# The last LayerNorm of a decoder layer: normalised by ScalarE on the way out of PSUM instead of by VectorE in place

## What was changed

Moments from the bank, one scaled copy.

VectorE's `ys` now reads the PSUM bank. GpSimd makes, beside `rstd`, `-mean` and the offset `-mean * rstd`. ScalarE's `ye` comes after that: it writes `bank * rstd + offset` into `y`, which is stored as it is, and only then is the bank given back. VectorE's in-place pass is gone. In the loop `ye` is listed later than before, between the exponentials: `ye.0` ahead of `exps.4.0`, and `ye.1` to `ye.3` between the two halves `exps.n.0` and `exps.n.1`. The tables of the last two bodies are reordered in the same way.

```diff
--- before.py
+++ after.py
@@ -718,23 +718,23 @@
     SCHEDULE = """
         pT.0.0 pT.0.1 xq.3 norm.1 qe.3 ranks pT.0.2 scores.2 x1T.0 wo.0 gate_exp exps.2.0 wa.0 wo.1 exps.2.1 wa.1 split.0
         pT.1.0 pT.1.1 wo.2 norm.2 weigh x1T.1 pT.1.2 x2.0 scores.3 x1T.2 wa.2 wo.3 x2.1 exps.3.0 inv.0 pv.0 wa.3 exps.3.1 om.0 oT.0
-        pT.2.0 pT.2.1 yv.0 norm.3 hT.0 pT.2.2 x2.2 scores.4 x1T.3 yw.0 ye.0 xq.0 x2.3 exps.4.0 qe.0 exps.4.1 split.1
-        pT.3.0 pT.3.1 yv.1 norm.4 ys.0 hT.1 pT.3.2 scores.5 x2T.0 yw.1 ye.1 y.0 inv.1 pv.1 exps.5.0 exps.5.1 om.1 oT.1
-        pT.4.0 pT.4.1 yv.2 norm.5 ys.1 hT.2 pT.4.2 scores.6 x2T.1 yw.2 ye.2 y.1 gate.0 exps.6.0 ga.0 exps.6.1
-        pT.5.0 pT.5.1 yv.3 norm.6 ys.2 hT.3 pT.5.2 scores.7 x2T.2 yw.3 ye.3 y.2 inv.2 pv.2 exps.7.0 exps.7.1 om.2 oT.2 split.2
-        pT.6.0 pT.6.1 gate.1 norm.7 ys.3 x2T.3 ga.1 pT.6.2 scores.0 xq.1 qe.1 y.3 gate.2 exps.0.0 ga.2 exps.0.1 split.3
+        pT.2.0 pT.2.1 yv.0 norm.3 hT.0 pT.2.2 x2.2 scores.4 x1T.3 yw.0 ys.0 xq.0 x2.3 ye.0 exps.4.0 qe.0 y.0 exps.4.1 split.1
+        pT.3.0 pT.3.1 yv.1 norm.4 hT.1 pT.3.2 scores.5 x2T.0 yw.1 ys.1 inv.1 pv.1 exps.5.0 ye.1 exps.5.1 y.1 om.1 oT.1
+        pT.4.0 pT.4.1 yv.2 norm.5 hT.2 pT.4.2 scores.6 x2T.1 yw.2 ys.2 gate.0 exps.6.0 ga.0 ye.2 exps.6.1 y.2
+        pT.5.0 pT.5.1 yv.3 norm.6 hT.3 pT.5.2 scores.7 x2T.2 yw.3 ys.3 inv.2 pv.2 exps.7.0 ye.3 exps.7.1 y.3 om.2 oT.2 split.2
+        pT.6.0 pT.6.1 gate.1 norm.7 x2T.3 ga.1 pT.6.2 scores.0 xq.1 qe.1 gate.2 exps.0.0 ga.2 exps.0.1 split.3
         pT.7.0 pT.7.1 gate.3 norm.0 ga.3 pT.7.2 scores.1 tanh xq.2 moments exps.1.0 silu qe.2 inv.3 pv.3 exps.1.1 om.3 oT.3
     """
 
...
...
@@ -1039,8 +1042,14 @@
                         pool.wait_ge(spread_y_ready, f * T + t + 1)
                         pool.tensor_tensor(rstd_y[:, k:k + 1], spread_y[:, k:k + 1], minus_half[:, 0:1],
                                            ALU.pow).then_inc(rstd_y_ready, 1)
+                        pool.tensor_tensor(minus_y[:, k:k + 1], mo_y[:, k, 0:1], minus_one[:], ALU.mult) \
+                            .then_inc(minus_y_ready, 1)
+                        pool.wait_ge(rstd_y_ready, f * T + t + 1)
+                        pool.wait_ge(minus_y_ready, f * T + t + 1)
+                        pool.tensor_tensor(offset_y[:, k:k + 1], minus_y[:, k:k + 1], rstd_y[:, k:k + 1], ALU.mult) \
+                            .then_inc(offset_y_ready, 1)
                     elif what == "y":
-                        pool.wait_ge(y_ready, f * T + t + 1)
+                        pool.wait_ge(y_in, f * T + t + 1)
                         pool.sem_inc(passed, 1)
                         pool.dma_start(out_d[bass.ds(f * T + t, 1)].rearrange("a p n -> p (a n)"),
                                        y[t % 2][:]).then_inc(stored[t % 2], 16)
@@ -1269,16 +1278,19 @@
                         act.activation(qT[:, at, :], bank[:], ACT.Copy).then_inc(mm_free[k], 1)
                         product_out(act, kind, i, "xq", at)
                         act.sem_inc(q_out, 1)
-                    elif what == "ye" and kind in APART:
-                        act.wait_ge(y_full, (f - (G - 2)) * T + at + 1)
+                    elif what == "ye":
+                        act.wait_ge(offset_y_ready, f * T + at + 1)
                         act.wait_ge(stored[at % 2], 16 * (f * (T // 2) + at // 2) + 16)
-                        act.activation(y[at % 2][:], scores[:, at, :], ACT.Copy).then_inc(y_in, 1)
-                    elif what == "ye":
-                        k, bank = mm_ready("yv", at)
-                        act.wait_ge(stored[at % 2], 16 * (f * (T // 2) + at // 2) + 16)
-                        act.activation(y[at % 2][:], bank[:], ACT.Copy).then_inc(mm_free[k], 1)
-                        product_out(act, kind, i, "yv", at)
-                        act.sem_inc(y_in, 1)
+                        k = at % 2
+                        bank = scores[:, at, :] if kind in APART else mmp[use("mm", kind, i, "yv", at)[0]][:]
+                        ins = act.activation(y[k][:], bank, ACT.Identity, bias=offset_y[:, k:k + 1],
+                                             scale=rstd_y[:, k:k + 1])
+                        if kind in APART:
+                            ins.then_inc(y_in, 1)
+                        else:
+                            ins.then_inc(mm_free[use("mm", kind, i, "yv", at)[0]], 1)
+                            product_out(act, kind, i, "yv", at)
+                            act.sem_inc(y_in, 1)
                     elif what == "split":
                         if whole[at] is ready[2]:
                             act.wait_ge(identity_added, C)
@@ -1320,9 +1332,6 @@
                     k, n = use("mm", kind, i, *key)
                     dve.wait_ge(mm_full, n + 1)
                     return k, mmp[k]
-
-                def layernorm(out, moments, rstd):
-                    return dve.tensor_scalar(out, out, moments, rstd, ALU.subtract, ALU.mult)
 
                 def masked_scores(n):
 
@@ -1438,15 +1447,15 @@
                         half_w[:].unsqueeze(3).broadcast_to([P, T, E, INNER]), ALU.mult).then_inc(hid_ready, 1)
 
                 def mixture_moments(t):
-                    dve.wait_ge(y_in, f * T + t + 1)
-                    dve.sem_inc(passed, 1)
-                    chain_f.link(dve.bn_stats(stats[:], y[t % 2][:]), f)
+                    if kind in APART:
+                        dve.wait_ge(y_full, (f - (G - 2)) * T + t + 1)
+                        dve.wait_ge(mo_y_ready, f * T + t)
+                        bank = scores[:, t, :]
+                    else:
+                        bank = mm_ready("yv", t)[1][:]
+                    chain_f.link(dve.bn_stats(stats[:], bank), f)
                     dve.sem_inc(passed, 1)
                     dve.bn_aggr(mo_y[:, t % 2, :], stats[:]).then_inc(mo_y_ready, 1)
-
-                def finish_y(t):
-                    dve.wait_ge(rstd_y_ready, f * T + t + 1)
-                    layernorm(y[t % 2][:], mo_y[:, t % 2, 0:1], rstd_y[:, t % 2:t % 2 + 1]).then_inc(y_ready, 1)
 
                 for what, *numbers in PLANS[kind]:
                     at = numbers[0] if numbers else 0
@@ -1479,8 +1488,6 @@
                         low(hT[at % 2][1][:], hT[at % 2][0][:, 0:2, :], 2, what, at)
                     elif what == "ys":
                         mixture_moments(at)
-                    elif what == "y":
-                        finish_y(at)
                     elif what == "x1T":
                         low(x1T[1][:, :, at * P:(at + 1) * P], x1T[0][:, :, at * P:(at + 1) * P], C, what, at)
                 if m is not None:
```

More of the change, by code:

```diff
@@ L731, in post_part @@
             yv.0 yv.1 wo.0 ranks gate_exp wo.1 wa.0 yv.2 weigh wo.2 wa.1 x2.0 wo.3 wa.2 x2.1 yv.3 wa.3 x2.2 hT.0 x2T.0 x2.3 yw.0 x2T.1 gate.0
-            hT.1 ye.0 ga.0 ys.0 x2T.2 gate.1 yw.1 y.0 ga.1 ye.1 x2T.3 hT.2 gate.2 ys.1 ga.2 hT.3 gate.3 ga.3 yw.2 ye.2 yw.3 y.1 moments
-            tanh silu ys.2 ye.3 y.2 ys.3 y.3
+            hT.1 ys.0 ga.0 ye.0 x2T.2 gate.1 yw.1 y.0 ga.1 ys.1 ye.1 x2T.3 hT.2 gate.2 y.1 ga.2 hT.3 gate.3 ga.3 yw.2 yw.3 moments
+            tanh ys.2 silu ye.2 y.2 ys.3 ye.3 y.3
         """,
         "F": """
-            yv.0 yv.1 ranks gate_exp yv.2 weigh yv.3 hT.0 hT.1 yw.0 ye.0 yw.1 ye.1 ys.0 hT.2 hT.3 yw.2 y.0 ye.2 ys.1 yw.3 y.1
-            ys.2 ye.3 y.2 ys.3 y.3
+            yv.0 yv.1 ranks gate_exp yv.2 weigh yv.3 hT.0 hT.1 yw.0 ys.0 yw.1 ye.0 ys.1 hT.2 ye.1 hT.3 yw.2 y.0 ys.2 yw.3 y.1
+            ye.2 ys.3 y.2 ye.3 y.3
         """,
@@ L852, in post_part @@
         rstd_y = sb("rstd_y", [P, 2])
+        minus_y = sb("minus_y", [P, 2])
+        offset_y = sb("offset_y", [P, 2])
         square = sb("square", [P, E * PV])
@@ L917, in post_part @@
         rstd_y_ready = sem("rstd_y_ready")
-        y_ready = sem("y_ready")
+        minus_y_ready = sem("minus_y_ready")
+        offset_y_ready = sem("offset_y_ready")
         stored = [sem(f"stored{i}") for i in range(2)]
```

## The computation

```python
def _layernorm(x, axis=-1, eps=1e-05):
    m = jnp.mean(x, axis=axis, keepdims=True)
    v = jnp.var(x, axis=axis, keepdims=True)
    return (x - m) / jnp.sqrt(v + eps)

# x is [4, 2048, 512] float32
x = _layernorm(x + attention(x))                  # causal, ALiBi, one head
x = _layernorm(x + cross_attention(ctx, x))       # 16 heads, 154 context rows
x = _layernorm(x + mixture(x))                    # the rows of this study
# mixture: V = x Wv + bv; two of 8 experts by rank; V + sum over experts of w_e * (silu(V W1_e) W2_e)
```

## Where the time went without the edit

| what | value |
| --- | --- |
| time, median of 3 runs | 2745.98 us (2736.84 to 2746.66) |
| the profiled execution: its time, its span | 2748.4 us, 2746.9 us |
| TensorE busy over the span, mean granted clock | 94%, 0.981 |
| VectorE, ScalarE, GpSimd busy over the span | 49%, 45%, 24% |
| 1600 to 2600 us, loop of `post_part`: TensorE, ScalarE, VectorE, GpSimd busy | 933.8, 666.0, 618.8, 383.5 us of 1000 |
| ScalarE copy of a bank to `y` (line 1279) | 56 times, median 597 ns |
| ScalarE copy of an SBUF row with scale and bias (line 1259) | 812 ns |

### Its profile

One profiled execution on the slowest core, in us unless ns is written; L12 is line 12 of the kernel. 1 busy time (PEld: TensorE's weight loads), 2 busy tenths in 40 slices (PEclk: granted clock), 3 DMA queues, 4 the chain that ended last, 5 costly groups with the idle time before them and its releaser, 6 DMA issues.

```text
span 2746.9 us, 46627 instructions
## 1 busy us (share of the span) xinstructions
PE 2572.7 (94%) x14504; PEld 2029.9 (74%) x14504; DVE 1340.7 (49%) x4703; ACT 1230.3 (45%) x3555; POOL 666.1 (24%) x1142
## 2 busy tenths in 40 slices
PE   8999999999999999999678999999999999999997
PEld 4778878888878888888456777777777777767776
DVE  1443334333433344333356565665666656666655
ACT  1222222222222223222577676666666667666652
POOL 2110001100110001100123333344333433334343
PEclk9999999999999999999789999999999999999999
DMA  4210011101111012002111111111101111112101
GB/s 141 96 50 32 24 49 60 39 24 35 63 50 31 24 51 62 29 30 93 53 45 45 45 52 31 52 55 49 52 31 52 60 45 52 31 52 60 33 28 39
DMA packets 59861, 133.44 MB, mean 49 GB/s; under 512 B 7586, under 2 KB 10787, under 8 KB 59684
## 3 DMA queue, kind: packets, MB, share of 16 engines
q1 hardware_dynamic: 43172, 77.01, 9.2%
q0 software_dynamic: 16512, 54.38, 5.8%
HBM read 93.78 MB, written 37.59 MB: 48 GB/s over the span
## 4 chain that ended last, share of the span: by engine, by line
PE 29%; DVE 9%; ACT 7%; issue 5%; POOL 1%; DVEq 0%; DMA 0%; ACTq 0%; SPq 0%; POOLq 0%
PE p_mmp L56 6%; PE p_mmp L57 6%; PE p_mmp L58 6%; ACT post_probs L1251 4%; PE p_trp L1094 3%; DVE post_probs L1336 2%; PE p_trp L1142 2%; PE p_mmp L1166 2%; PE p_mmp L1164 2%; PE p_scores L1129 1%; ACT post_hT_hi L1218 1%; DVE post_x1T_lo L1315 1%; PE p_trp L1153 1%; DVE post_hT_lo L1315 1%; DVE post_x L1358 1%
## 5 line engine op out<-in xcount | busy, mean ns | idle before, releaser
L1251 ACT ACTIVATE post_probs<-post_probs,post_shift 128x154 f32<-128x154 f32 x1024 | 418.6, 411 | 103.3 <-DVE post_shift L1339 95.2
L591 ACT ACTIVATE attn_pT_hi<-a_trp 128x512 fp32r<-128x512 f32 (+3 forms) x160 | 85.1, 532 | 555.7 <-PE a_trp L518 555.7
L1336 DVE CUSTOM_DVE_ANT_0 post_probs<-p_scores,post_mask_row 128x154 f32<-128x154 f32 x1024 | 253.5, 313 | 44.9 <-PE p_scores L1129 36.2
L56 PE MATMUL scores<-attn_xT_hi,attn_qT_lo 128*128 128x512 f32 (+3 forms) x640 | 232.0, 363 | 8.8 <-issue 5.0
L58 PE MATMUL scores<-attn_xT_hi,attn_qT_hi 128*128 128x512 f32 (+3 forms) x640 | 232.1, 363 | 0.0
L57 PE MATMUL scores<-attn_xT_lo,attn_qT_hi 128*128 128x512 f32 (+3 forms) x640 | 232.0, 362 | 0.0
L56 PE MATMUL a_mmp<-attn_v_hi,attn_pT_lo 128*128 128x512 f32 x544 | 222.5, 409 | 1.8 <-DVE attn_pT_lo L658 1.8
L58 PE MATMUL a_mmp<-attn_v_hi,attn_pT_hi 128*128 128x512 f32 x544 | 213.3, 392 | 0.0
L57 PE MATMUL a_mmp<-attn_v_lo,attn_pT_hi 128*128 128x512 f32 x544 | 212.5, 391 | 0.0
L666 DVE CUSTOM_DVE_ANT_0 attn_probs<-scores,attn_alibi 128x512 f32<-128x512 f32 (+3 forms) x160 | 97.9, 612 | 232.6 <-PE scores L58 226.9
L1251 ACT ACTIVATION_READ_ACCUMULATOR post_probs<-post_probs,post_shift 128x1 f32 x1024 | 192.2, 188 | 0.0
(11 more groups left out here) (244 smaller groups left out, 6473.9 us busy)
## 6 DMA issues: line engine op xcount, KB each, us to landing
attn_x_in<-xT_tiles_in SPq DMA_DIRECT2D x64, 256.0 KB, 2.7
attn_res<-x_rows_in POOLq DMA_DIRECT2D x64, 256.0 KB, 2.9
x<-attn_res POOLq DMA_DIRECT2D x64, 256.0 KB, 2.4
post_x<-x SPq DMA_DIRECT2D x16, 1024.0 KB, 5.2
post_x_res<-x SPq DMA_DIRECT2D x64, 256.0 KB, 2.6
result<-post_y POOLq DMA_DIRECT2D x64, 256.0 KB, 2.4
post_kT<-ctx_kT SPq DMA_DIRECT2D x16, 308.0 KB, 3.6
post_vm<-ctx_vm SPq DMA_DIRECT2D x16, 256.0 KB, 2.9
```

Of the source, the lines that this page charges most:

```text
L56: pe.matmul(out, ll, rh, start=start, stop=False, skip_group_check=skip)
L591: act.activation(pT[m % 2][0][:, 0:w], trp[bank_of("tr", kind, key)][:, 0:w], ACT.Copy) \
L1251: act.activation(head, head, ACT.Exp, bias=shift[:, at % 2, j:j + 1], scale=float(DH) ** -0.5, accum_out=row_sum[:, at % 2, j:j + 1]).then ...
L1336: dve.tensor_tensor_reduce(probs[n % 2][:, j, :], scores[:, j % 4, at:at + CTX], mask_row[:], 1.0, CUT, ALU.add, ALU.max, row_max[:, j:j + ...
```

## A guess before measuring

TensorE was taken to bound the loop, busy 934 of 1000 us. Losses of 3.7 us per group made some 50 us, 40 after overlap, with 1 us saved at the end: 2785 us, range 2745 to 2808.

## Timing with the edit

New time over old: 1.0282, so slower.

The changed kernel takes 2821.14 us in the median (2817.35 to 2823.84) against 2745.39 us (2736.84 to 2746.66) before. The ratio is 1.0282, 95% interval 1.0257 to 1.0307: slower by 76 us. The profiled execution has a span of 2821.3 us against 2746.9 us.

A forecast was written before the change was run, and what follows sets the result against it.

The forecast's parts named there:

- the per-tile losses: In the loop, the larger of two delays per tile: 1.1, 0.8, 0.9, 0.9 us, 3.7 us per group, some 50 us.
- a discount of 10 us for overlap: Over the loop's groups: some waits will overlap, so 40 us of the 50 were taken.
- what lies around the loop: At the end of the program: a VectorE pass is saved, 1 us.
- What the change takes away: One VectorE pass of 540 ns per tile, 35 us over 64 tiles, little of it on the path.
- the held bank: Tile at 2043 us: scaled copy ends about 2047.2, TensorE wants the bank at 2046.6, a wait of about 0.7 us.
- ScalarE's late emptying of the transpose banks: ScalarE waits in order, so emptying slips 1.0 us, or 1.7 where the copy precedes both exponential halves; slack about 0.5 us.
- The third tile: Third tile of a group in the loop: larger of the two delays put at 0.9 us.
- The first tile: First tile of a group in the loop: larger of the two delays put at 1.1 us.

## Afterwards

### Why the prediction had the direction and not the size

The prediction said slower, 2785 us, at most 2808; the kernel took 2821 us, 76 us more than before instead of 40. The way of the cost was right and four terms of its sum were not: the per-tile losses gave 60 us instead of 50, a discount of 10 us for overlap did not happen, the clock cost 10 us that the sum had at nothing, and what lies around the loop lost 4 us where 1 us of gain was put.

**The main cause.** Before, the PSUM bank was free 1.0 to 1.1 us after the start of its last product. After the change the bank waits for VectorE's statistics, GpSimd's four small operations and then a scaled copy, 4.2 to 4.4 us, and ScalarE, which works in order, stands still for part of it. TensorE wants the bank back sooner. In the loop this costs 4.7 us per iteration at full clock (85.3 to 90.0 us in the mean), 13 times. With GpSimd taken off that path (constant scale and bias, so rows not normalised) and nothing else made cheaper, the kernel took 2756 us; with 0.5 us more of GpSimd on it, 2883 us; with the bank copied out at once and the scaling done later from the row, all of it still on ScalarE, 2747 us against 2743 us for the original beside it. That last run holds every part of the change except the long hold of the bank, the wait in ScalarE's queue and VectorE's read of the bank, and it costs nothing that can be measured. VectorE's read isn't the main cause either: it was still there in the run of 2756 us, with the longer copy, and that run is only 17 us over the original beside it, 2739 us. How those 17 us are shared is not shown.

**What the change takes away is worth nearly nothing: right.** The prediction held VectorE's pass of 0.54 us per tile to be off the path. With it left out by itself, the original went from 2743 to 2739 us, a ratio of 0.9970 to 1.0003, which includes no change. TensorE's long wait for VectorE's low parts was 36.0 us before and 35.9 after.

**The two ways in which it costs: right, and they are distinct.** The prediction named the held bank, and ScalarE's late emptying of the transpose banks. TensorE's wait for the first went from nothing to 34.5 us, for the second from 13.1 to 34.4 us. Moving the first tile's copy behind four exponentials removed the second (kernel at 2790 us; counted from 1500 us on, 9.5 us originally, 30.8 changed and 12.7 here) and left the first (33.4 us).

**The size per iteration: 3.7 us predicted, 5.0 measured.** That is the sum of the four steps that hold a tile, 1.1, 0.8, 0.9 and 0.9 us predicted and 1.45, 0.91, 1.60 and 1.04 measured; the rest of an iteration was 0.3 us shorter in the mean, which gives the 4.7 us. Two terms were clearly too small.
- The third tile was put at 0.9 us and measured 1.60 us. The wait for the bank alone was 1.34 us there. Before the change TensorE came back to that bank 2.8 us after the start of its last product, with only twelve products of 328 columns, which start 0.15 us apart, and eight transposes in between; for the second tile it was 3.5 us. A hold of 4.4 us less 2.8 is 1.6. The hold was worked out for the second tile only, where 4.3 less 3.5 gives 0.8 and 0.91 was measured.
- The first tile was put at 1.1 us: ScalarE's emptying of the transpose banks 1.7 us late, with a slack of about 0.5. It measured 1.45: the emptying came 1.81 us late (11.38 us into the step instead of 9.57), so only 0.36 us of that was slack.

A part of every tile's hold is the longer copy. The prediction let it run for 0.7 us, and with scale and bias from SBUF it took 0.78. The Trainium skill, page "ScalarE: Activation LUTs", section "What ACT_TABLE_LOAD costs", says that each one-column pointer operand adds about 93 ns to an ACTIVATE; two of them make 186 ns. The trace agrees: 777 against 597 ns for the plain copy, 180 ns. By itself that is small: with only this longer copy in the original, the time was 2742 against 2739 us.

**"Some waits will overlap, so I take 40 of the 50": wrong.** No loss made up for another. Each of the four steps lengthened by the same amount in every iteration of the trace, to within 0.03 us. That TensorE's lost time in one step only shifts the whole pattern of the next is how I read it. The discount had no row behind it.

**The clock was left out of the sum.** An iteration at a granted clock of 0.98 takes 1.5 us longer than one at 1.00. In the traces that was 3 of 12 full iterations before (one of them at 0.96) and 9 of 12 after, some 10 us. The fall follows the wait of 2.5 us that both kernels have once per group: in one such place TensorE had been busy 1.51 of 4 us, then the granted clock was 0.72 and 0.50. Why it fell more often after the change, though that wait is no longer, isn't settled by these runs. Among the variants the share varied too: 2 of 12 with the first tile's copy moved, 6 of 12 with GpSimd off the path. With 0.5 us more of GpSimd on the path it fell twice in an iteration, the second time behind a wait of 1.84 us for the bank. That extra 0.5 us, four times in 14 iterations, is some 28 us, and the kernel took 62 us longer; the clock is most of the rest. The Trainium skill, page "TensorE: Matmul & The Clock Gate", section "What's actually happening", gives the two levels, 1.2 and 2.4 GHz, and says that recent idleness lowers the clock; the trace agrees, with 0.50 granted and products 0.43 us apart instead of 0.23.

**Around the loop: 1 us of gain predicted, 4 us of loss measured.** The two iterations that follow the loop lengthened by 6.0 us (76.4 to 82.4) and 5.1 us (40.9 to 46.0); the last stretch shortened by 4.4 us (39.3 to 34.9), and the time ahead of the loop was 2.6 us shorter in this execution. The first of these still runs the loop's steps. Part of both losses is the clock, granted at 0.96 and 0.94 there instead of 0.98 and 1.00. In the second, the chain of work that ended last in the kernel after shows the same mechanism with another customer:
```profile
2778.41 0.56 POOL post_rstd_y L1043
2779.49 0.78 ACT post_y L1286
2780.26 0.49 ACT post_x2T_hi L1227
2780.78 0.70 DVE post_x2T_lo L1327
2781.62 0.87 PE p_trp L1103 x3
```
TensorE's transposes waited for a low part. VectorE makes it from a high part, and that stood in ScalarE's queue behind the copy of a finished tile. The sum of both traces' differences is then 57 us for twelve iterations at full clock (4.74 each), 3 us for the shorter iteration ahead of them, 10 us for the clock, and 4 us for what lies around, 74 us; the spans differ by 74.4.

### What to carry to other kernels

When a consumer that used to copy a bank and go is asked to wait for something computed from the bank, count two prices for every tile: the time from last product to release against the work that TensorE has until it needs that bank again, at the spacing of its starts and not at its durations (0.15 against 0.31 us for the products of 328 columns here); and the time for which the waiting engine's own queue stands still, against the slack of whatever comes behind in it. Do it for each position of the schedule, as the tightest one decides, and do not discount waits that sit in different steps: here none made up for another. If the engine must do the final scaling, copy the bank out first and scale the row later: that cost 52 us more of ScalarE's time here and none of the kernel's that could be measured.

### What the runs showed of the hardware

- The granted clock turned a small wait into a larger loss: 0.5 us added to a path that already made TensorE wait brought 0.5 us in three steps and 2.07 us in the one where the wait reached 1.84 us and the clock fell behind it. Behind the 1.34 us that the same wait had without the 0.5 us, the clock stayed at 1.00.
- A ScalarE copy of 128x512 from PSUM took 597 ns plain and 777 ns with scale and bias as one-column operands; the same scaled pass from an SBUF row took 807 ns.
- VectorE's statistics took 687 ns from the bank and 695 from the row, so the source makes next to no difference. Reading the bank does tie VectorE and ScalarE together: the Trainium skill, page "PSUM — Partial Sum Buffer", section "PSUM bank collisions raise a hardware error", says that two different engines must not be on one bank and the same partitions at once, reads included. All kernels here order these reads, so no run shows it.
